# The linear stages of director and genre two slabs earlier in each quarter, and one fold of the check ahead of the last slab

## What was changed

The copies of the director and genre products on ScalarE follow slab 2 of a quarter instead of slab 4. On TensorE the linear stages of rate and director follow slab 3 instead of 5, and that of genre follows slab 4 instead of 6. VectorE's additions follow slabs 4 and 5 instead of 6 and 7. The fold, which was done at the end of each quarter, is done once, behind slab 8 of the last quarter; slab 9 of that quarter is ORed into half 0 alone, and ScalarE's reduction waits for that last check. VectorE's last quarter is written out behind a loop over the other three.

```diff
@@ ScalarE, in a quarter
-                    if s == 4:
+                    if s == 2:
                         act.wait_ge(dir_mm, past(q + 1))
                         act.wait_ge(lin_mm, past(4 * q))
                         group_copy(dir_hm, dir_sl, 0)
...
@@ ScalarE, behind the quarters
-            act.wait_ge(folded, past(NQ))
+            act.wait_ge(checked, past(NQ * SLABS))
             nc.scalar.activation(x_bf[:, 0, 0, :], seen[:, 0, :].bitcast(U16), ACT.Relu, bias=minus_one[:, 0:1],
                                  accum_out=worst[:, :]).then_inc(excess, 1)
@@ VectorE
-            with dve.Fori(0, NQ) as q:
+            def quarter(q, final):
                 dve.wait_ge(tail_conv, q + 1)
-                dve.wait_ge(folded, past(q))
+                dve.wait_ge(half_checked, past(q * SLABS))
...
                     nc.vector.tensor_copy(x_bf[:, s % BRING, 0, :], x_raw[:, s % XRING, 0, :]).then_inc(part0_conv, 1)
                     dve.wait_ge(part0_conv, q * SLABS + s + 1)
                     dve.wait_ge(half_checked, past(q * SLABS + s))
+                    if final and s == SLABS - 1:
+                        dve.wait_ge(folded, past(1))
                     nc.vector.tensor_tensor(seen[:, 0, :], seen[:, 0, :], x_bf[:, s % BRING, 0, :].bitcast(U32),
                                             ALU.bitwise_or).then_inc(half_checked, 1)
...
-                    nc.vector.tensor_tensor(seen[:, 1, :], seen[:, 1, :], x_bf[:, s % BRING, 1, :].bitcast(U32),
+                    half = 0 if final and s == SLABS - 1 else 1
+                    if half == 0:
+                        dve.wait_ge(half_checked, past(q * SLABS + s + 1))
+                    nc.vector.tensor_tensor(seen[:, half, :], seen[:, half, :], x_bf[:, s % BRING, 1, :].bitcast(U32),
                                             ALU.bitwise_or).then_inc(checked, 1)
-                    if s == 6:
+                    if final and s == SLABS - 2:
+                        dve.wait_ge(half_checked, past(q * SLABS + s + 1))
+                        dve.wait_ge(checked, past(q * SLABS + s + 1))
+                        nc.vector.tensor_tensor(seen[:, 0, :], seen[:, 0, :], seen[:, 1, :], ALU.bitwise_or).then_inc(folded, 1)
+                    if s == 4:
...
                         add_term(q, 1, lin0)
-                    if s == 7:
+                    if s == 5:
                         add_term(q, 2, lin1)
...
                 nc.vector.tensor_copy(him[:, 0, :], act_hm[:, :]).then_inc(act_hm_copied, 1)
-                dve.wait_ge(half_checked, past((q + 1) * SLABS))
-                dve.wait_ge(checked, past((q + 1) * SLABS))
-                nc.vector.tensor_tensor(seen[:, 0, :], seen[:, 0, :], seen[:, 1, :], ALU.bitwise_or).then_inc(folded, 1)
                 add_term(q, 3, lin0)
+            with dve.Fori(0, NQ - 1) as q:
+                quarter(q, False)
+            quarter(NQ - 1, True)
@@ TensorE
-                with pe.Fori(3, 6) as s:
-                    slab_mm(q, s, actor)
+                slab_mm(q, 3, actor)
...
                 linear(DIR, lin0, 0)
-                slab_mm(q, 6, actor)
+                slab_mm(q, 4, actor)
...
                 linear(GEN, lin1, 1)
-                with pe.Fori(7, SLABS) as s:
+                with pe.Fori(5, SLABS) as s:
                     slab_mm(q, s, actor)
```

## What the kernel has to compute

```python
def _multihot_emb(idx_int, W):
    x = idx_int.astype(jnp.float32)
    emb = jnp.einsum('bv,ev->be', x, W)
    return emb / jnp.sum(x, axis=1, keepdims=True)
rate_emb = emb_rate[rate_idx]
genre_emb = _multihot_emb(genre_idx, W_genre)
director_emb = _multihot_emb(director_idx, W_director)
actors_emb = _multihot_emb(actors_idx, W_actor)
feats = jnp.concatenate((rate_emb, genre_emb, director_emb, actors_emb), axis=1)
return jnp.einsum('bf,ef->be', feats, W_lin) + b_lin
```

## The kernel as it stood

| | before |
|---|---|
| median of 3 runs | 228.58 us (228.54 to 228.72) |
| the profiled execution's own span | 227.0 us |
| TensorE matmul busy | 180.7 us (80%) |
| VectorE busy | 199.9 us (88%) |
| ScalarE busy | 90.4 us (40%) |
| GpSimd busy | 44.0 us (19%) |
| mean rate of the DMA | 386 GB/s over the span |

### Profiler output for the unedited kernel

The page is one execution under the profiler, slowest core; times in us unless marked ns, Lnnn a source line. Parts: engine busy times, 40 slices in busy tenths (PEclk is TensorE's granted clock), DMA queues, the critical chain, the costliest instruction groups (busy, mean ns, idle before and its releaser), DMA issues. The chain is left out here.

```text
span 227.0 us, 3923 instructions
## 1 busy us (share of the span) xinstructions
PE 180.7 (80%) x860; PEld 91.5 (40%) x884; DVE 199.9 (88%) x228; ACT 90.4 (40%) x119; POOL 44.0 (19%) x33
## 2 busy tenths in 40 slices
PE   0000699999994899899994999899984999899983
PEld 0000244456543334356533334366433344366433
DVE  3379999999987999999977999999977999999973
ACT  3286523822226154422236154422336055322423
POOL 8880000000004930000005920000005920000000
PEclk9999999999998599999998599999998599999998
DMA  6999999999999999999999999999999999999700
GB/s 185 394 413 426 412 414 414 415 415 409 404 416 416 411 415 417 415 420 412 409 416 416 413 416 417 415 419 414 408 417 417 412 416 416 416 417 418 311 0 23
DMA packets 18420, 87.54 MB, mean 386 GB/s; under 512 B 2096, under 2 KB 2608, under 8 KB 13168
## 3 DMA queue, kind: packets, MB, share of 16 engines
q1 hardware_dynamic: 18416, 87.50, 95.3%
HBM read 86.97 MB, written 0.52 MB: 385 GB/s over the span
## 5 line engine op out<-in xcount | busy, mean ns | idle before, releaser
L482 PE MATMUL act_hm<-x_bf,w_parts 128*128 (+1 forms) x240 | 91.0, 379 | 3.9 <-DVE x_bf L396 3.3
L483 PE MATMUL act_sl<-x_bf,w_parts 128*128 (+1 forms) x240 | 91.0, 379 | 0.8
L312 ACT CAST x_bf<-x_raw 128x1024 bf16<-128x1024 int32 x40 | 41.8, 1045 | 105.1 <-DMA x_raw<-x_stream 51.0
L410 DVE TENSOR_TENSOR seen<-seen,x_bf 128x1024 uint32<-128x1024 uint32 x40 | 49.7, 1242 | 3.7
L399 DVE TENSOR_TENSOR seen<-seen,x_bf 128x1024 uint32<-128x1024 uint32 x40 | 50.1, 1252 | 1.4
L396 DVE CAST x_bf<-x_raw 128x2048 bf16<-128x2048 int32 x40 | 49.3, 1233 | 1.0 <-DVE seen L387 1.0
L482 PE MATMUL dir_hm<-x_bf,w_parts 128*128 (+1 forms) x68 | 31.7, 466 | 11.1 <-DVE x_bf L396 10.9
L482 PEld LDWEIGHTS act_hm<-x_bf,w_parts 128*128 (+1 forms) x252 | 25.0, 99 | 37.4 <-issue 11.0
L483 PEld LDWEIGHTS act_sl<-x_bf,w_parts 128*128 (+1 forms) x252 | 24.6, 98 | 25.4
L483 PE MATMUL dir_sl<-x_bf,w_parts 128*128 (+1 forms) x68 | 31.3, 460 | 0.0
L262 POOL CAST onehot<-rate_i 6x512 f32<-6x512 int32 x4 | 2.9, 724 | 136.2 <-PE lin L507 136.2
(11 more groups left out here) (51 smaller groups left out, 106.8 us busy)
## 6 DMA issues: line engine op xcount, KB each, us to landing
x_raw<-x_stream SPq DMA_DIRECT2D x40, 1024.0 KB, 18.5
x_raw<-x_stream SPq DMA_DIRECT2D x80, 512.0 KB, 18.7
w<-w_all SPq DMA_DIRECT2D x1, 2016.0 KB, 9.5
w<-w_all SPq DMA_DIRECT2D x1, 608.0 KB, 4.1
out<-out_sb SPq DMA_DIRECT2D x4, 128.0 KB, 17.1
small_sb<-small SPq DMA_DIRECT2D x1, 260.5 KB, 4.8
tail_raw<-x_dirtail SPq DMA_DIRECT2D x4, 20.0 KB
rate_i<-rate SPq DMA_DIRECT2D x4, 12.0 KB
```

The source lines that it names most:

```text
L312: nc.scalar.copy(x_bf[:, s % BRING, 1, 0:(HALF - 2) * COLS], x_raw[:, s % XRING, 1, 0:(HALF - 2) * COLS]).then_inc(part1_conv, 1)
L410: nc.vector.tensor_tensor(seen[:, 1, :], seen[:, 1, :], x_bf[:, s % BRING, 1, :].bitcast(U32), ALU.bitwise_or).then_inc(checked, 1)
L482: nc.tensor.matmul(hm[:, :], w_hm, chunk(s, j), start=start, stop=False, skip_group_check=True)
L483: return nc.tensor.matmul(sl[:, :], w_sl, chunk(s, j), start=start, stop=False, skip_group_check=True)
```

## Measured

Change in run time: +0.74%.

The changed kernel takes 230.75 us (median of 5 runs, 229.49 to 231.09) against 228.60 us (228.54 to 228.72) for the kernel before: the ratio is 1.0074, with a 95% interval of 1.0059 to 1.0089. The runs lie 1.6 us apart, where the five of the kernel before lie within 0.2 us (22 later ones lie within 0.9 us). The profiled execution is one of the shorter ones.

What follows compares the result with a forecast made beforehand. The prediction took the DMA stream, VectorE and TensorE to press on a quarter's end, with VectorE never idle through the last quarter's slabs. Its sum was 228.58 + 1.2 (fold) - 0.05 (earlier stages) = 229.7 us, between 229.0 and 230.1.

Steps and rivals of the forecast that it cites:

- The fold: Last quarter, between the check of slab 8 and the conversion of slab 9, on VectorE without a gap: about 1.2 us later.
- The way to the end: After slab 9's conversion: TensorE's last slab, copy, linear stage, addition and store (issued at 224.49 us) follow about 1.2 us later.
- Moving the stages takes nothing away: Linear stages and additions two slabs ahead: last slab's conversion still at 215.31 us, TensorE gains slack that counts little; -0.05 us.

## Afterwards

### Why the prediction was wrong

Two things slow the kernel. The fold, put ahead of the last slab, costs 1.42 us (229.89 us with the fold's part alone, 228.47 us with only VectorE's last quarter written out), and the earlier linear stages cost 0.91 us (229.72 against 228.81 us with them alone). Writing out the last quarter gives 0.34 us back. The forecast was 229.7 us, slower by the fold and by nothing else; measured were 230.75 us in the first 5 runs and 230.91 us in the next 5.

**The fold: right, and somewhat too small.** The prediction said that the fold had stood in a wait of VectorE for the last linear stage, that taking it out of quarters 0 to 2 only lengthens this wait, and that ahead of slab 9 it delays all that follows by its 1.2 us. The wait ahead of the reciprocal did grow from 1.02 to 2.15 us, and from the first conversion of quarter 1 to that of quarter 2 it is 50.78 us before and 50.79 us after. In the traces the conversion of slab 9 follows the check of slab 8 by 2.48 us instead of 1.14 us, so the fold's place costs 1.34 us and not 1.2: it needs the result of the check that stands right ahead of it, and starts 1.33 us after that check's start, where the conversion, which needs nothing of it, started 1.14 us after.

**The way to the end: right.** The last slab's matmuls, the copy, the linear stage, the addition and the store all moved by the same amount; the store was issued at 225.94 us instead of 224.49 us.

**"Moving the stages takes nothing away": the step that failed.** The prediction gave the earlier stages -0.05 us: the same VectorE work stands ahead of the last slab, and TensorE only gains slack. They cost 0.91 us. The argument was drawn from the last quarter, and there it holds; the loss is in quarter 0. There TensorE's first matmuls of 512 columns start 0.43 us apart, up to about 30 us, and then 0.22 us apart; in later quarters the spacing of 0.43 us goes with a granted clock of 0.50, which is 1.2 GHz, and 0.22 us with 1.00, 2.4 GHz. The Trainium skill ("TensorE: Matmul & The Clock Gate", Part 1: The HAM clock gate (the "warmup" mystery)) says that the throttled clock is the default, which activity releases, and that one kernel has more or fewer slow matmuls from run to run; the traces agree, with the change at 29.7, 30.4 and 31.1 us in three executions.

So TensorE enters slab 1 late and gains on VectorE only slowly: 16 matmuls at 0.22 us are 3.45 us, against 4.05 us that VectorE takes for a slab. Behind slab 5, in the kernel before, it had gained just enough, and VectorE found the director's linear stage done. Behind slab 3 it has not, and VectorE waits at the addition. These are, in quarter 0 of the kernel before, in quarter 0 of the changed kernel and in its quarter 1, the last row of that stage's matmuls and the reciprocal that begins the addition:

```profile
52.21 0.39 PE L507 MATMUL lin<-small_sb,products 128*128 128x64 f32 x2
52.84 0.17 DVE L375 RECIPROCAL inv<-lin 128x4 f32<-128x4 f32 x1
...
44.48 0.39 PE L516 MATMUL lin<-small_sb,products 128*128 128x64 f32 x2
44.90 0.18 DVE L375 RECIPROCAL inv<-lin 128x4 f32<-128x4 f32 x1 [0.21 <-PE lin L516]
...
94.82 0.39 PE L516 MATMUL lin<-small_sb,products 128*128 128x64 f32 x2
95.78 0.17 DVE L375 RECIPROCAL inv<-lin 128x4 f32<-128x4 f32 x1
```

A reciprocal that waits starts 0.42 us behind the start of that row; in the kernel before it was 0.63 us, so only 0.2 us were to spare. The director's addition starts 0.29 us late in the first execution of the changed kernel (0.62 us from the copy ahead of it to the reciprocal, instead of 0.33 us), and the genre's loses 0.12 us more (1.26 us from the check ahead of it, instead of 1.14 us). The quarter behind it is no shorter than before (50.79 us against 50.78 us), so the delay stays until the end.

Only quarter 0 loses by this, although TensorE begins the others slowly too: in quarter 1 the spacing of 0.43 us lasts from 74.86 to 80.37 us. But there VectorE is held up itself: its first two slabs take 5.36 and 4.58 us, against 4.06 and 4.05 us in quarter 0, and the reciprocal starts 0.96 us behind that row. A few of its operations there are longer (a conversion of 128x512 takes 1.48 us instead of 0.42 us), at a time when GpSimd is at work on the rates; whether the one makes the other is not shown.

The length of quarter 0, from VectorE's first conversion in it to the first of quarter 1, shows the size:

| kernel | matmuls change spacing at about | quarter 0 |
|---|---|---|
| before | 31.1 us | 48.96 us |
| the last quarter written out alone | 31.3 us | 49.05 us |
| the fold alone moved | 30.8 us | 48.92 us |
| before, TensorE busy ahead of quarter 0 | 28.8 us | 48.95 us |
| stages alone moved | 29.6 us | 49.37 us |
| after, first execution | 29.7 us | 49.33 us |
| after, another execution | 30.4 us | 49.68 us |
| after, TensorE busy ahead of quarter 0 | 28.6 us | 48.92 us |

With the stages moved, 0.4 to 0.8 us are lost, more the later the change of spacing comes; with the stages in their old place it is 0.13 us at most, at 31.3 us. With 17 matmuls of zeros ahead of quarter 0 the loss is gone from it, the changed kernel takes 230.23 us instead of 230.91 us, and the kernel before, with the same matmuls, is unchanged (228.89 us, ratio 1.0006, 0.9996 to 1.0015). An estimate from the table: half a microsecond for each microsecond that the change comes later makes about 0.4 + 0.7 = 1.1 us at 31.1 us, which would account for most of the long runs; none of the traces is of such a run, so this is not shown.

**Not foreseen: the written-out last quarter gains.** With that alone the kernel took 228.47 us, ratio 0.9986 (0.9977 to 0.9995). In its trace the last quarter's first conversion follows the reciprocal of the addition before by 1.88 us instead of 2.08 us; that is 0.20 of the 0.34 us. The gain hid a part of the two losses.

Left open is the rest of the stages' cost: with the busy start the changed kernel is still at 230.23 us, and the fold alone at 229.89 us. The intervals of their ratios overlap (1.0053 to 1.0079, 1.0041 to 1.0067), so there may be no rest. In the one trace with the busy start VectorE loses 0.4 us in the last quarter, ahead of the check of slab 4, in a place where no other trace shows a loss; that is about as much, and its cause is open.

### What to carry to other kernels

Work that fills a wait on a full engine is free there, and has its whole price anywhere else, plus what it waits for itself: look at the idle time beside an operation before moving or saving it. Slack between two engines is read in every repetition of a loop and at the new place, the first repetition above all, and not from the last one alone. Runs that spread more than those of the kernel before can be a sign of such a lost slack, if there are enough of them: here the kernel before lay within 0.2 us in 5 runs and within 0.9 us in 22. Then several executions have to be looked at, since one profile may show a mild one.

### What the runs showed of the hardware

In quarter 0 of the changed kernel, and of the kernel before, the column of the granted clock reads 1.00 in the stretch from 26 to 28 us, while the matmuls there start 0.43 us apart, as they do in quarter 1 where the column reads 0.50 (the changed kernel; stretch in us, its length, TensorE's busy time and instructions, granted clock, busy share of the DMA engines, GB/s):

```profile
26.00:28.00 2.00, 2.00 (x6) 1.00 0.99 412
76.00:78.00 2.00, 2.00 (x6) 0.50 1.06 432
```

In the kernels with matmuls of zeros the stretch from 26 to 28 us, with the same slow spacing, reads 0.50. So in quarter 0 the spacing of the matmuls tells the level, and the column alone does not.

Nearly 7 us of matmuls of zeros did not hold the clock over the pause ahead of slab 0: with idle times of 0.84 and 1.14 us around two matmuls it fell between 24 and 26 us (0.80 in the mean of that stretch, 0.50 in the next).
